# Convolution and whitening on one core: the intermediate tensor stored channel by channel, tiles of four row pairs

## The chip, the cores and the metric

The kernel runs on one core of a Trainium2 chip. The metric is the device time of one execution in microseconds. A core has TensorE (PE, with its weight loads PEld), VectorE (DVE), ScalarE (ACT), GpSimd (POOL) and SyncE (SP), which here issues every DMA; 16 DMA engines move the data between DRAM and the on-chip memory (SBUF). MB below means 1,048,576 bytes where a tile or a channel is meant, and 10^6 bytes in rates.

## The reference

The input x is 4 images of 64 channels of 256 x 256 float32 values. Layer 0 is a long convolution: a filter per channel, the outer product of two 256-long filters that a small sine network makes, is applied in both directions, and x times a bias per channel is added. Layer 1 whitens the channels: it samples every ninth pixel, forms a 64 x 64 covariance, takes its inverse square root by five Newton-Schulz steps and multiplies all centred pixels by it.

```python
hx = _implicit_filter(z, Xw1, ..., t, deltas)      # 256 taps per channel
hy = _implicit_filter(z, Yw1, ..., t, deltas)
k = jnp.transpose(jnp.einsum('ijk,imk->ijmk', hx, hy)[0], (2, 0, 1))
k_f = jnp.fft.rfft2(k, s=(512, 512)) / 512
u_f = jnp.fft.rfft2(x, s=(512, 512))
y = jnp.fft.irfft2(u_f * k_f, s=(512, 512))[..., :256, :256]
x = y + x * bias[:, None, None]
...
x1 = jnp.transpose(x, (1, 0, 2, 3)).reshape(64, -1)
x1_s = x1[:, ::9]
cov = x1_s @ x1_s.T / x1_s.shape[1] + 0.01 * jnp.eye(64)
deconv = _isqrt_newton_schulz(cov, 5)
out = deconv @ (x1 - jnp.mean(x1_s, axis=-1, keepdims=True))
```

## The kernel before

**Stage one, the convolution** (64 channels, the function `channels`, four channels per loop body). A channel of all four images is one 1 MB tile in SBUF: 128 partitions are image rows, and a partition holds, for each image and each of its two blocks of 128 rows (`HB`), one row of 256 values, 2048 in all. A row of one image in both blocks is `IMG` = 512 values. SyncE loads it (`load_x`, line 241) and the filter (`load_hankel`, line 254); TensorE convolves along both axes (lines 654 to 657); VectorE adds the bias term into `y_sb` (line 537). GpSimd masks it and VectorE sums it for the covariance (lines 380 and 547). SyncE stores the channel to the DRAM tensor `y_dram`, named "convolved" (`store_y`, line 263): `y_dram` is laid out by image, row block and channel, so the 2048 values of a partition go out as 8 pieces of 256 values, 1 KB each.

**Between the stages** TensorE forms the covariance (line 703) and the Newton-Schulz steps run on 128 x 128 matrices that hold the 64 x 64 matrix twice, once for each half of the partitions. The result `dmat` serves tiles whose partitions are 64 channels, twice.

**Stage two, the whitening.** `y_dram` is read back in 64 tiles (`TILES`) of 128 partitions x 2048 values. A tile is 8 rows (`TROWS`) of one image in both of its row blocks: partition = row block and channel. `load_tile` (line 295) is one DMA of 128 rows of 8 KB, 128 KB apart in DRAM. TensorE multiplies each 512 columns by `dmat` (line 736), four matmuls in two units of two; ScalarE evicts the first unit (line 461) and VectorE the second (line 632), each 1024 values a partition, into one of four output slots (`O_SLOTS`). `store_tile` (line 301) stores a tile with two DMAs, one for each row block, of 64 partitions and 8 KB each. There are 16 input slots (`T_SLOTS`): 13 tiles are loaded once the last channel is stored, three more after the covariance, and tile t + 16 is loaded when the matmuls of tile t are done. SyncE handles, tile by tile: wait for the matmuls, load tile t + 16, wait for both evictions, store tile t. An eviction waits until the tile that had its slot four tiles earlier has landed in DRAM. All DMAs go through SyncE's queue, in order.

Of the kernel before, what the change touches and what calls it, by code (L numbers as in the profile page):

```python
# [17 lines left out]
F32 = mybir.dt.float32  # L18
# [6 lines left out]
P = 128  # L25
B, C, S = 4, 64, 256
EMB, ORDER = 33, 64
HB = S // P
# [16 lines left out]

UNROLL = 4
X_SLOTS = 4
TROWS = 8
TILES = B * (P // TROWS)
T_SLOTS = 16  # L50
O_SLOTS = 4
UNITS = 2
# [2 lines left out]
def conv_whiten(nc, x, first, hidden, columns, bias, out):  # L55
# [1 line left out]


    g_dram = nc.dram_tensor("filters", [2 * C, GLEN], F32, kind="Internal").ap()
    y_dram = nc.dram_tensor("convolved", [B * HB * C, P * S], F32, kind="Internal").ap()  # L60

    with ExitStack() as ctx:
        def sb(name, shape, dt=F32):
# [18 lines left out]
        at += 2 * PW  # L82
        z_sb = arena[:, at:at + z_cols].rearrange("p (r m) -> p r m", m=ZW)
        mask_scratch = [arena[:, at + k * YW:at + (k + 1) * YW] for k in range(3)]
        TW = TROWS * S

        t_in = [arena[:, k * TW:(k + 1) * TW] for k in range(at // TW)]

# [109 lines left out]
        def bank(k, u):  # L198

            return (k % 2) * 4 + 2 * u  # L200
# [23 lines left out]
        @block.sync  # L224
        def _(sp):
            sp.dma_start(first_sb, first).then_inc(params_loaded, 16)
            sp.dma_start(col[:], columns).then_inc(params_loaded, 16)

            sp.wait_ge(w_zeroed, 1)
            for k in range(2):  # L230
                h = slice(k * ORDER, (k + 1) * ORDER)
                sp.dma_start(w_sb[h, :, h], hidden[h, :].rearrange("p (l n) -> p l n", l=3)
                             ).then_inc(params_loaded, 16)

            def load_x(i, cc, ahead):
                c = channel(i, cc + ahead)
                if not known(i, c):
                    return

                wait(sp, y_done, PAIRS * (c - X_SLOTS) + PAIRS)  # L240
                sp.dma_start(x_sb[(cc + ahead) % X_SLOTS], x[bass.ds(c, 1), :, :].rearrange("o p n -> (o p) n")).then_inc(
                    x_loaded[(cc + ahead) % X_SLOTS], 16)

            def load_hankel(i, cc, ahead):
                c = channel(i, cc + ahead)
                if not known(i, c):
                    return
                k = (cc + ahead) % 2

                wait(sp, flipped, c - 1)  # L250
                wait(sp, t_lo_done, c - 1)

                src = bass.AP(tensor=g_dram.tensor, offset=c * GLEN, ap=[[1, P], [C * GLEN, 2], [1, S]])
                sp.dma_start(hankel[k], src).then_inc(hankel_loaded[k], 16)

            def store_y(i, cc, behind):
                c = channel(i, cc - behind)
                if not known(i, c):
                    return
                k = (cc - behind) % 2  # L260
                wait(sp, y_done, PAIRS * (c + 1))
                dst = bass.AP(tensor=y_dram.tensor, offset=c * P * S, ap=[[S, P], [C * P * S, B * HB], [1, S]])
                sp.dma_start(dst, y_sb[k].rearrange("p (i w) -> p i w", w=S)).then_inc(y_stored[k], 16)

            for c in range(X_SLOTS - 1):
                load_x(0, 0, c)
            sp.dma_start(bias_sb[:], bias.to_broadcast([P, C])).then_inc(bias_loaded, 16)

            sp.wait_ge(filt_ready, 1)
            sp.dma_start(g_dram, filt).then_inc(filt_stored, 16)  # L270
            sp.wait_ge(filt_stored, 16)
            load_hankel(0, 0, 0)
            load_hankel(0, 0, 1)

            def step(i, cc):
                load_hankel(i, cc, 2)
                load_x(i, cc, X_SLOTS - 1)
                store_y(i, cc, 1)

            channels(sp, step)  # L280
            store_y(C // UNROLL - 1, UNROLL, 1)


            for k in range(2):
                sp.wait_ge(y_stored[k], 16 * (C // 2))

            sp.wait_ge(z_done, C - 1)
            sp.wait_ge(z_last_done, PAIRS)
            sp.wait_ge(y_done, PAIRS * C)

            def load_tile(t, k):

                src = bass.AP(tensor=y_dram.tensor, offset=(t - k) * (HB * C * TW) + k * TW,
                              ap=[[P * S, HB * C], [1, TW]])
                sp.dma_start(t_in[k], src).then_inc(t_loaded[k], 16)

            def store_tile(t, k):
                for h in range(HB):
                    dst = bass.AP(tensor=out.tensor, offset=(t - k) * (HB * C * TW) + h * P * S + k * TW,
                                  ap=[[S * S, C], [1, TW]])  # L300
                    sp.dma_start(dst, t_out[k % O_SLOTS][h * C:(h + 1) * C, :]).then_inc(t_stored[k % O_SLOTS], 16)  # L301

            def tile(t, k, j):
                if not isinstance(t, int) or t + T_SLOTS < TILES:

                    sp.wait_ge(t_mm[UNITS - 1], t + 1)
                    load_tile(t + T_SLOTS, k)

                sp.wait_ge(t_act, t + 1)
                sp.wait_ge(t_dve, t + 1)  # L310
                store_tile(t, k)

            for k in range(early):
                load_tile(k, k)

            sp.wait_ge(cov_mm, 1)
            for k in range(early, T_SLOTS):
                load_tile(k, k)
            tile_loop(sp, tile)
            for k in range(O_SLOTS):  # L320
                sp.wait_ge(t_stored[k], 32 * (TILES // O_SLOTS))

# [72 lines left out]
        def _(act):  # L395
# [59 lines left out]
            def tile(t, k, j):  # L455
                act.wait_ge(t_mm[0], t + 1)

                wait(act, t_stored[k % O_SLOTS], stored_before(t, k))
                src = ps[:, bank(k, 0):bank(k, 0) + 2, :].rearrange("p r n -> p (r n)")
                dst = t_out[k % O_SLOTS][:, 0:TW // 2]  # L460
                nc.scalar.activation(dst, src, ACT.Identity, bias=small[:, 6:7]).then_inc(t_act, 1)  # L461

            tile_loop(act, tile)
# [2 lines left out]
        def _(dve):  # L466
# [159 lines left out]
            def tile(t, k, j):  # L626
                dve.wait_ge(t_mm[1], t + 1)

                wait(dve, t_stored[k % O_SLOTS], stored_before(t, k))
                src = ps[:, bank(k, 1):bank(k, 1) + 2, :].rearrange("p r n -> p (r n)")  # L630
                dst = t_out[k % O_SLOTS][:, TW // 2:TW]
                nc.vector.tensor_scalar(dst, src, small[:, 6:7], None, ALU.add).then_inc(t_dve, 1)  # L632

            tile_loop(dve, tile)
# [2 lines left out]
        def _(pe):  # L637
# [89 lines left out]

            def tile(t, k, j):

                pe.wait_ge(t_loaded[k], 16 * (j + 1))  # L730
                for u in range(UNITS):

                    wait(pe, t_dve if u else t_act, t - 1)
                    for r in range(2):
                        row = 2 * u + r
                        last = mm(ps[:, bank(k, u) + r, :], dmat, t_in[k][:, row * IMG:(row + 1) * IMG],  # L736
                                  start=True, stop=True)
                    last.then_inc(t_mm[u], 1)
# [32 lines left out]
```

## Time and profile before

| | us |
|---|---|
| median of 3 runs | 973.43 (973.03 to 973.54) |
| the profiled execution, its own time | 973.54 |
| its span, first to last instruction | 971.7 |
| TensorE busy | 869.6 |
| VectorE, ScalarE, GpSimd busy | 535.5, 335.2, 470.8 |

The page cuts the span into 40 slices of 24.3 us and gives each engine's busy share in tenths, the busy share of the 16 DMA engines, and what they moved. Windows give the same for any stretch, with the clock that TensorE was granted. A DMA share slightly over 1 means that the packets' own times, added up, are a little more than the stretch. The kernel moves 285.9 MB (10^6) in 113,553 packets. The chain of waits follows the work that ended last back to what released it.

### The profile page before, as it was taken

The page shows a single profiled execution, that of the slowest core. Times are in us where ns is not written, and L with a number is a line of the kernel's source. Part 1 is how long each engine was busy: PE and PEld are TensorE (multiplying, and loading weights), DVE is VectorE, ACT ScalarE, POOL GpSimd, SP SyncE. Part 2 cuts the span into 40 slices and gives each one's busy share as a digit, 9 for nine tenths or more (in the row PEclk, how much of TensorE's full clock was granted, in tenths as well). Part 3 has the DMA queues.
Part 4 walks back from the last instruction along what each step waited for, and adds up shares of the span by engine and source line. Part 5 has one row for each costly group of instructions (what it writes and reads, how often), then busy time and mean ns, then how long its engine had stood idle before and what let it go on. Part 6 is the DMA issues. An engine that isn't in the chain of part 4 may idle for free.

```text
span 971.7 us, 16079 instructions
## 1 busy us (share of the span) xinstructions
PE 869.6 (89%) x5904; PEld 723.7 (74%) x5904; DVE 535.5 (55%) x507; ACT 335.2 (34%) x522; POOL 470.8 (48%) x151
## 2 busy tenths in 40 slices
PE   2799999999999999999999999896987777777795
PEld 0799999999999999999999999894432222222242
DVE  4567677677677676776776776702322222222232
ACT  2344444444444444444444444200222222222232
POOL 3387787787787877877877878400000000000000
PEclk9999999999999999999999999996999999999998
DMA  3499989999999999889999888397999999999999
GB/s 138 104 261 241 262 270 231 276 244 250 266 239 273 256 243 271 244 250 277 239 256 279 221 276 240 130 404 294 375 426 426 425 426 425 426 427 426 425 330 294
DMA packets 113553, 285.90 MB, mean 294 GB/s; under 512 B 6875, under 2 KB 88956, under 8 KB 88956
## 3 DMA queue, kind: packets, MB, share of 16 engines
q1 hardware_dynamic: 113532, 285.62, 91.0%
q8 instruction: 13, 0.21, 0.1%
q14 instruction: 8, 0.07, 0.0%
HBM read 151.18 MB, written 134.41 MB: 294 GB/s over the span
## 4 chain that ended last, share of the span: by engine, by line
PE 72%; DMA 21%; DVE 4%; SPq 1%; ACT 1%; issue 1%; DVEq 0%; ACTq 0%
PE ps L657 23%; DMA out<-arena 19%; PE ps L654 13%; PE ps L655 13%; PE ps L656 12%; PE ps L736 7%; PE ps L703 3%; DVE arena L632 1%; SPq L301 1%; DMA arena<-x 1%; ACT arena L461 0%; DMA block_space<-filters 0%; PE ps L644 0%; PE ps L718 0%; PE ps L722 0%
## 5 line engine op out<-in xcount | busy, mean ns | idle before, releaser
L380 POOL TENSOR_TENSOR arena<-arena,mask 128x2048 f32<-128x2048 f32 x63 | 311.5, 4945 | 126.1 <-DVE arena L537 126.1
L632 DVE TENSOR_SCALAR arena<-ps,small 128x1024 f32<-128x1024 f32 x64 | 82.2, 1284 | 207.4 <-PE ps L736 129.9
L657 PE MATMUL ps<-t_f,v_f 128*128 128x128 f32 x1024 | 196.3, 273 | 0.0
L657 PE MATMUL ps<-t_f,arena 128*128 128x128 f32 x1024 | 196.2, 273 | 0.0
L736 PE MATMUL ps<-arena 128*128 128x512 f32 x352 | 160.8, 605 | 38.3 <-ACT arena L461 38.0
L654 PE MATMUL ps<-t_hi,x_hi 128*128 128x256 f32 x512 | 186.8, 365 | 8.7 <-DVE t_lo L522 8.7
L654 PE MATMUL ps<-t_hi,v_hi 128*128 128x256 f32 x512 | 186.2, 364 | 0.0
L537 DVE SCALAR_TENSOR_TENSOR arena<-arena,bias_sb,ps 128x1024 f32<-128x1024 f32 x128 | 163.9, 1280 | 35.7 <-PE ps L657 31.5
L425 ACT COPY v_f<-ps 128x512 f32<-128x512 f32 x128 | 75.1, 587 | 258.4 <-PE ps L657 258.4
L736 PEld LDWEIGHTS ps<-arena 128*128 128x128 f32 x352 | 64.8, 191 | 133.4 <-issue 92.5
L512 DVE TENSOR_TENSOR v_lo<-ps,v_hi 128x512 fp32r<-128x512 f32 x128 | 87.8, 686 | 133.7 <-ACT v_hi L427 133.7
L340 POOL TENSOR_TENSOR x_lo<-arena,x_hi 128x1024 fp32r<-128x1024 f32 x64 | 152.5, 2384 | 13.2 <-ACT x_hi L418 13.2
L657 PEld LDWEIGHTS ps<-t_f,v_f 128*128 128x128 f32 x1024 | 158.0, 190 | 0.0
L657 PEld LDWEIGHTS ps<-t_f,arena 128*128 128x128 f32 x1024 | 156.5, 190 | 0.0
L461 ACT ACTIVATE arena<-ps,small 128x1024 f32<-128x1024 f32 x64 | 71.3, 1114 | 231.0 <-DMA out<-arena 199.9
L547 DVE TENSOR_REDUCE arena<-arena 128x2088 f32 (+1 forms) x63 | 146.3, 2323 | 0.0
L656 PE MATMUL ps<-t_hi,v_lo 128*128 128x256 f32 x512 | 144.5, 282 | 0.0
L655 PE MATMUL ps<-t_lo,x_hi 128*128 128x256 f32 x512 | 144.0, 281 | 0.0
L655 PE MATMUL ps<-t_lo,v_hi 128*128 128x256 f32 x512 | 143.8, 281 | 0.0
L656 PE MATMUL ps<-t_hi,x_lo 128*128 128x256 f32 x512 | 143.0, 279 | 0.0
L654 PEld LDWEIGHTS ps<-t_hi,x_hi 128*128 128x128 f32 x512 | 98.4, 192 | 9.4 <-issue 9.4
L655 PEld LDWEIGHTS ps<-t_lo,x_hi 128*128 128x128 f32 x512 | 98.7, 193 | 0.0
(99 smaller groups left out, 871.6 us busy)
## 6 DMA issues: line engine op xcount, KB each, us to landing
arena<-x SPq DMA_DIRECT2D x64, 1024.0 KB, 8.7
convolved<-arena SPq DMA_DIRECT2D x64, 1024.0 KB, 10.8
out<-arena SPq DMA_DIRECT2D x128, 512.0 KB, 15.2
arena<-convolved SPq DMA_DIRECT2D x44, 1024.0 KB, 19.1
block_space<-filters SPq DMA_DIRECT2D x64, 256.0 KB, 14.0
t_in_own<-convolved SPq DMA_DIRECT2D x8, 1024.0 KB, 19.3
filter_space<-convolved SPq DMA_DIRECT2D x4, 1024.0 KB, 19.7
block_space<-convolved SPq DMA_DIRECT2D x4, 1024.0 KB, 19.7
```

The costliest lines, as they stand in the source:

```text
L340: nc.gpsimd.tensor_tensor(x_lo[k][:], row_block_0((cc + ahead) % X_SLOTS), x_hi[k][:].bitcast(F32), ALU.subtract).then_inc(x_lo_done, 1)
L380: nc.gpsimd.tensor_tensor(masked[k][:, :, 0:S], y_sb[k].rearrange("p (i w) -> p i w", w=S), mask[:].rearrange("p (i w) -> p i w", w=S), AL ...
L425: nc.scalar.copy(v_f32[pair][:], ps_v[pair][:, :, S:2 * S])
L512: nc.vector.tensor_tensor(v_lo[pair][:], ps_v[pair][:, :, 0:S], v_hi[pair][:].bitcast(F32), ALU.subtract).then_inc(v_lo_done, 1)
L537: nc.vector.scalar_tensor_tensor(y_sb[cc % 2][:, half], x_sb[cc % X_SLOTS][:, half], bias_sb[:, bass.ds(c, 1)], ps_y[pair].rearrange("p a ...
L547: nc.vector.tensor_reduce(z_of(bass.ds(c, 1)).rearrange("p r j o -> p r (j o)"), masked[(cc - behind) % 2].rearrange("p i w -> p (i w)").r ...
L632: nc.vector.tensor_scalar(dst, src, small[:, 6:7], None, ALU.add).then_inc(t_dve, 1)
L654: mm(wide, hi[:, im, cols], t_hi[k][:, f, :], start=True, stop=False)
L655: mm(wide, hi[:, im, cols], t_lo[k][:, f, :], start=False, stop=False)
L656: mm(wide, lo[:, im, cols], t_hi[k][:, f, :], start=False, stop=False)
L657: last = mm(o[:, im, m * S + P:(m + 1) * S], block1[:, im, cols], t_f32[k][:, f, :], start=False, stop=True)
L736: last = mm(ps[:, bank(k, u) + r, :], dmat, t_in[k][:, row * IMG:(row + 1) * IMG], start=True, stop=True)
```

## The change

The number of tiles, their size and the arithmetic stay. `y_dram` becomes `[C, P, B * IMG]`, the layout that a channel has in SBUF: a channel is 1 MB in one piece and a partition's 2048 values are 8 KB in one piece. A tile of stage two is now 4 rows of two images in both row blocks: partition = image and channel. `load_tile` becomes two DMAs, one for each image of the pair, of 64 channels x 4 rows x 512 values (2 KB pieces; channels are 1 MB apart). `store_tile` stays two DMAs, now one for each image, of 64 channels x 2 row blocks x 1024 values (4 KB pieces). The two evictions read as before and write each row's two blocks to different places of the output slot, in runs of 256 values. TensorE waits for twice the count on a tile's semaphore.

```diff
-TROWS = 8
-TILES = B * (P // TROWS)
+TROWS = 4
+TILES = PAIRS * (P // TROWS)
...
-    y_dram = nc.dram_tensor("convolved", [B * HB * C, P * S], F32, kind="Internal").ap()
+    y_dram = nc.dram_tensor("convolved", [C, P, B * IMG], F32, kind="Internal").ap()
...
-        TW = TROWS * S
+        TW = TROWS * IMG
...
-                dst = bass.AP(tensor=y_dram.tensor, offset=c * P * S, ap=[[S, P], [C * P * S, B * HB], [1, S]])
-                sp.dma_start(dst, y_sb[k].rearrange("p (i w) -> p i w", w=S)).then_inc(y_stored[k], 16)
+                sp.dma_start(y_dram[bass.ds(c, 1), :, :].rearrange("o p n -> (o p) n"), y_sb[k]).then_inc(y_stored[k], 16)
...
             def load_tile(t, k):
-                src = bass.AP(tensor=y_dram.tensor, offset=(t - k) * (HB * C * TW) + k * TW,
-                              ap=[[P * S, HB * C], [1, TW]])
-                sp.dma_start(t_in[k], src).then_inc(t_loaded[k], 16)
+                for b in range(2):
+                    src = bass.AP(tensor=y_dram.tensor,
+                                  offset=(t - k % PAIRS) * (TROWS * B * IMG // PAIRS) + (k % PAIRS * 2 + b) * IMG,
+                                  ap=[[P * B * IMG, C], [B * IMG, TROWS], [1, IMG]])
+                    sp.dma_start(t_in[k][b * C:(b + 1) * C, :].rearrange("c (r n) -> c r n", r=TROWS),
+                                 src).then_inc(t_loaded[k], 16)
 
             def store_tile(t, k):
-                for h in range(HB):
-                    dst = bass.AP(tensor=out.tensor, offset=(t - k) * (HB * C * TW) + h * P * S + k * TW,
-                                  ap=[[S * S, C], [1, TW]])
-                    sp.dma_start(dst, t_out[k % O_SLOTS][h * C:(h + 1) * C, :]).then_inc(t_stored[k % O_SLOTS], 16)
+                for b in range(2):
+                    dst = bass.AP(tensor=out.tensor,
+                                  offset=(t - k % PAIRS) * (TROWS * S // PAIRS) + (k % PAIRS * 2 + b) * C * S * S,
+                                  ap=[[S * S, C], [P * S, HB], [1, TROWS * S]])
+                    sp.dma_start(dst, t_out[k % O_SLOTS][b * C:(b + 1) * C, :].rearrange(
+                        "c (h n) -> c h n", h=HB)).then_inc(t_stored[k % O_SLOTS], 16)
...
-                src = ps[:, bank(k, 0):bank(k, 0) + 2, :].rearrange("p r n -> p (r n)")
-                dst = t_out[k % O_SLOTS][:, 0:TW // 2]
+                src = ps[:, bank(k, 0):bank(k, 0) + 2, :].rearrange("p r (h w) -> p r h w", h=HB)
+                dst = t_out[k % O_SLOTS].rearrange("p (h r w) -> p r h w", h=HB, r=TROWS)[:, 0:2]
...
-                pe.wait_ge(t_loaded[k], 16 * (j + 1))
+                pe.wait_ge(t_loaded[k], 32 * (j + 1))
```

VectorE's eviction is changed as ScalarE's, for rows 2 and 3 of the tile.

The order of SyncE's DMAs at the end of stage one and the start of stage two, before ("convolved" is `y_dram`; a shape is what one DMA moves; the last rows are the first tile of the loop):

```order
61 L263 DMA convolved<-arena 128x8x256 [waits y_done] x4
62 L295 DMA arena<-convolved 128x2048 [waits z_last_done,z_done,y_done,y_stored1,y_stored0]
63 L295 DMA arena<-convolved 128x2048 x7
68 L295 DMA arena<-convolved 128x2048 [waits cov_mm]
69 L295 DMA arena<-convolved 128x2048 x2
70 L295 DMA arena<-convolved 128x2048 [waits t_mm1]
71 L301 DMA out<-arena 64x2048 [waits t_dve,t_act]
72 L301 DMA out<-arena 64x2048
```

And after the change (the store's shape is that of the DRAM side, 64 channels x 2 row blocks merged to 128 rows):

```order
61 L262 DMA convolved<-arena 128x2048 [waits y_done] x4
62 L296 DMA arena<-convolved 64x4x512 [waits z_last_done,z_done,y_done,y_stored1,y_stored0]
63 L296 DMA arena<-convolved 64x4x512 x15
68 L296 DMA arena<-convolved 64x4x512 [waits cov_mm]
69 L296 DMA arena<-convolved 64x4x512 x5
70 L296 DMA arena<-convolved 64x4x512 [waits t_mm1]
71 L296 DMA arena<-convolved 64x4x512
72 L304 DMA out<-arena 128x1x1024 [waits t_dve,t_act]
73 L304 DMA out<-arena 128x1x1024
```

Each tile load is two DMAs where there was one; waits and their order are as before.

## Rows read from the trace of the kernel before

**Rows 1.** The page's 40 slices of 24.3 us: busy tenths, DMA share, rate.

```profile
PE   2799999999999999999999999896987777777795
DMA  3499989999999999889999888397999999999999
GB/s 138 104 261 241 262 270 231 276 244 250 266 239 273 256 243 271 244 250 277 239 256 279 221 276 240 130 404 294 375 426 426 425 426 425 426 427 426 425 330 294
```

**Rows 2.** Windows: stretch, length, busy PE, PEld, DVE, ACT, POOL; clock; DMA share; GB/s.

```profile
100.00:300.00 200.00, 200.00 (x1737) 200.00 (x1735) 146.45 (x131) 87.50 (x152) 157.68 (x43) 1.00 0.95 254
680.00:700.00 20.00, 20.00 (x48) 8.84 (x47) 6.41 (x5) 5.57 (x5) 0.00 (x0) 1.00 0.95 360
730.00:900.00 170.00, 127.49 (x277) 49.55 (x276) 44.94 (x35) 39.01 (x35) 0.00 (x0) 1.00 1.01 426
925.00:965.00 40.00, 36.65 (x86) 15.96 (x84) 15.29 (x12) 13.26 (x12) 0.00 (x0) 1.00 0.99 318
668.00:672.00 4.00, 2.65 (x9) 1.93 (x8) 1.07 (x4) 0.00 (x0) 0.00 (x0) 0.50 1.01 422
672.00:678.00 6.00, 5.31 (x11) 2.49 (x10) 0.51 (x2) 1.02 (x1) 0.00 (x0) 0.64 0.10 40
```

**Rows 3.** Waits in 730 to 900 us: waiter, releaser, us in total, times, longest.

```profile
ACT arena L461 <- DMA out<-arena: 132.9, 35, 3.9
```

**Rows 4.** The chain that ended last: start us, us, what.

```profile
627.62 27.81 PE ps L703 x232
...
673.52 22.26 PE ps L736 x48
...
904.67 17.63 DMA out<-arena
...
923.65 38.02 PE ps L736 x88
```

**Rows 5.** Short windows, for the price of packets.

```profile
405.00:406.00 1.00, 1.00 (x11) 1.00 (x10) 1.00 (x2) 0.57 (x2) 0.00 (x0) 1.00 1.08 384
414.00:415.00 1.00, 1.00 (x11) 1.00 (x10) 1.00 (x1) 0.79 (x2) 0.00 (x0) 1.00 1.04 373
628.00:630.00 2.00, 2.00 (x14) 2.00 (x13) 1.85 (x2) 0.00 (x0) 0.00 (x0) 0.64 1.04 346
27.00:28.00 1.00, 0.00 (x0) 0.00 (x0) 0.97 (x2) 0.00 (x0) 0.00 (x0) 1.00 0.96 95
940.00:945.00 5.00, 5.00 (x13) 2.28 (x12) 1.76 (x2) 1.67 (x2) 0.00 (x0) 1.00 1.03 292
```

**Rows 6.** SyncE's issues in order: start us, us of these issues, line, count.

```profile
631.15 4.12 SPq L295 DMA_DIRECT2D arena<-convolved  x8
...
636.81 5.42 SPq L295 DMA_DIRECT2D t_in_own<-convolved  x2
655.44 23.52 SPq L295 DMA_DIRECT2D arena<-convolved  x4
```

**Rows 7.** Groups by line: shapes and count | busy us, mean ns | idle before.

```profile
L512 DVE TENSOR_TENSOR v_lo<-ps,v_hi 128x512 fp32r<-128x512 f32 x128 | 87.8, 686 | 133.7 <-ACT v_hi L427 133.7
L632 DVE TENSOR_SCALAR arena<-ps,small 128x1024 f32<-128x1024 f32 x64 | 82.2, 1284 | 207.4 <-PE ps L736 129.9 <-DMA out<-arena 77.5
L522 DVE TENSOR_TENSOR t_lo<-block_space,t_hi 128x512 fp32r<-128x512 f32 x64 | 43.8, 685 | 0.1
...
L461 ACT ACTIVATE arena<-ps,small 128x1024 f32<-128x1024 f32 x64 | 71.3, 1114 | 231.0 <-DMA out<-arena 199.9 <-PE ps L736 31.0
```

**Rows 8.** The page's DMA issues: count, KB each, median us to landing.

```profile
convolved<-arena SPq DMA_DIRECT2D x64, 1024.0 KB, 10.8
out<-arena SPq DMA_DIRECT2D x128, 512.0 KB, 15.2
```

More of the change, by code:

```diff
@@ L629, in tile @@
                 wait(dve, t_stored[k % O_SLOTS], stored_before(t, k))
-                src = ps[:, bank(k, 1):bank(k, 1) + 2, :].rearrange("p r n -> p (r n)")
-                dst = t_out[k % O_SLOTS][:, TW // 2:TW]
+                src = ps[:, bank(k, 1):bank(k, 1) + 2, :].rearrange("p r (h w) -> p r h w", h=HB)
+                dst = t_out[k % O_SLOTS].rearrange("p (h r w) -> p r h w", h=HB, r=TROWS)[:, 2:4]
                 nc.vector.tensor_scalar(dst, src, small[:, 6:7], None, ALU.add).then_inc(t_dve, 1)
```

## The prediction, made before the changed kernel had run

> **What bounds the kernel now.** I read the page's 40 slices first, to find the stages [rows 1]. Up to slice 26 TensorE stands at 9 tenths and the DMA engines move some 250 GB/s; from slice 30 TensorE falls to 7 and the DMA rate is flat at 426 GB/s. So there are two kernels in one, and the change touches both. The windows [rows 2] put numbers on it. In 100 to 300 us, in the convolution, TensorE is busy 200.00 us of 200: nothing else can set the end there, though the DMA share is 0.95. In 730 to 900 us, in the whitening, TensorE is busy 127.49 of 170 us and the DMA share is 1.01: the 16 DMA engines are full (the share counts what packets took, so 1.01 is "never idle"). The waits of that stretch agree: ScalarE waits 132.9 us for stores of earlier tiles to land [rows 3]. The chain of waits shows where this bound starts and ends [rows 4]. TensorE's covariance run follows the last convolution work at 627.62; from 673.52 on tiles are made at TensorE's pace for a while; then come DMA pieces, the last of them at 904.67 for 17.63 us; and from 923.65 there are 38.02 us of matmuls without a gap, 88 records, 8 a tile, so the last 11 tiles run at 3.46 us each by TensorE again. The middle runs at 4.92 us a tile: 2 x 1.049 MB, in and out, by 426 GB/s.
>
> **The store of the convolved channels (line 263).** It stays one DMA of 1 MB per channel, but its pieces grow from 1 KB to 8 KB, 64 packets per DMA engine becoming 8. To price packets I need the time that one takes on an engine: 16 engines times bytes times share, divided by the rate. For 8 KB packets the full stretch gives 16 x 8192 x 1.01 / 426 = 310.7 ns [rows 2]. For 1 KB packets I take three stretches in which almost only line 263's packets run [rows 5]: 405 to 406 us gives 16 x 1024 x 1.08 / 384 = 46.1 ns, 414 to 415 us gives 45.7, 628 to 630 us (the last store alone, before any tile is loaded) gives 49.3. The mean is 47.0. So the store costs 64 x 47.0 = 3.01 us of each engine now and 8 x 310.7 = 2.49 us after: 0.5 us of DMA time less per channel. It is worth nothing: TensorE without a gap is the cover, and had it a gap, 0.5 us per channel is the most that could come of it. At the very end of the stage the last such store lands 0.5 us earlier and the first tile loads start that much earlier, but TensorE needs until 673.52 before it can use a tile [rows 4, 6], so that is hidden too.
>
> **The load of a tile (line 295).** 1 MB in 128 rows of 8 KB becomes two DMAs of 64 partitions by 4 rows of 2 KB, so 8 packets per engine become 32. No row shows a 2 KB packet, so I bound it: at the 8 KB rate a load stays at 2.49 us of engine time, at the 1 KB rate it takes 64 x 47.0 = 3.01 us, +0.52. Between them I lay a straight line, a fixed part and a part per byte: (310.7 - 47.0) / 7168 bytes is 0.0368 ns a byte, and the fixed part is 47.0 - 37.7 = 9.3 ns. A 2 KB packet then takes 84.7 ns, a load 32 x 84.7 = 2.71 us, +0.22 us. I choose the line because both its ends are this kernel's own SBUF-DRAM traffic with full queues.
>
> **The store of a tile (line 301).** Two DMAs remain, now one per image and not one per row block; pieces shrink from 8 KB to 4 KB, 8 packets per engine and tile become 16. The same line gives 160.0 ns each, 2.56 us, +0.074 us.
>
> **The sum.** In the saturated middle a tile costs one load and one store, 0.298 us of engine time more, 0.295 at the share of 1.01. How many tiles pay it? All 64 tiles are loaded, but 16 of them ahead of the stage. They are done by 672 us: the rate is 422 GB/s up to there and 40 after it [rows 2]. The next load is the fourth of a group of issues that ends at 655.44 + 23.52 = 679.0 [rows 6], so it is issued at about 678.6. 16 x 0.22 = 3.6 us more fit into these 6.6 us; without that cover they would be added. The last 11 tiles' stores run under TensorE's 3.46 us a tile, and 2.56 us fit. So 48 loads pay, and with them about 48 stores (64 less the last 11 and the few of the opening, give or take 4, 0.3 us). 48 x 0.295 = **14.2 us**. With the dearest reading of the 1 KB packet (49.3 ns) the sum is 18.1, with the cheapest (45.7) 11.9; with loads and stores both at the 1 KB rate it would be 2 x 0.52 x 48 = 50, with both at the 8 KB rate 0. I take 14.2, since the mean of three readings carries it. The profiled execution took 973.54 us, with a span of 971.7; its median over three runs is 973.43, 0.11 less. 973.54 + 14.2 - 0.11 = **987.6 us**.
>
> The trace has 9.3 ns fixed per packet [rows 2, 5]; the Trainium skill has less. "DMA: Bandwidth & Descriptors", section "Why small descriptors are slow (HBM only)", names a fixed overhead of about 3 cycles per packet beside 32-byte beats. At the page's 850 MHz that is an estimate of 3.5 ns, and the sum by it would be 48 x (24 + 8) x 3.5 ns = 5.4 us, a time near 979 (the third rival's milder case). The trace's 46 to 49 ns for 1 KB do not agree with the 41.2 ns that the page's rule makes, and the sum goes by the trace.
>
> **Parts with a price of nothing.** ScalarE's and VectorE's evictions (lines 461 and 632) write the same 1024 values a partition, now in runs of 256 values that hop. No row has such a write. The nearest is a hopping read: VectorE's line 522 reads backwards at 685 ns, and line 512, flat and of equal size, takes 686 [rows 7]. If it did cost something, ScalarE at 1114 ns and VectorE at 1284 ns have 3.46 us a tile even where TensorE sets the pace. Matmuls keep their number and form, and TensorE waits for one semaphore with twice the count. **SyncE's queue** gets a third more to do at each tile: four issues in place of three. Eight loads took 4.12 us to issue [rows 6], 0.5 each, so a tile's issues are about 2 us in 5.2, and nothing else stands in that queue. But the queue's depth is in packets: by 642.2 us SyncE had issued 13 loads, when about (642.2 - 632) / 2.46 = 4 had been moved, so some 9 x 8 = 72 packets per engine were held, an estimate from [rows 6]. After the change a tile is 48 packets, so only 1.5 tiles are ahead, some 8 us, and SyncE will stand blocked in its issues. Behind it are the store of the same tile and the next tile's load; ScalarE and VectorE wait for the stores. It costs nothing while each engine still has those 8 us queued, since the next tile's wait conditions are met long before. The price if that fails is in the first rival.
>
> **Rivals.** *First, loads in halves collide.* Each load DMA now fills 64 partitions, as each store DMA already drains 64. For it: where stores run alone on short queues, packets get slow: 940 to 945 us has a share of 1.03 at only 292 GB/s, 925 to 965 us 0.99 at 318, and the stage's opening, 680 to 700 us, 0.95 at 360 [rows 2, 5]. Against it: in 730 to 900 us the same half-wide stores, mixed with full loads, run at 426. If the loads ran at 292 / 1.03 = 283 GB/s all through, each would take 3.70 us, 1.24 more than its 2.46 of today, 48 x 1.24 = 59.5 and 3.5 for the stores: 1036 us. If it happens only while queues are short, the opening's shortfall of 20 us x (426 - 360) / 426 = 3.1 us comes a second time: 991, within my forecast. It decides from the point where the engines stay in step with each other after the opening. The Trainium skill speaks for this one: "SBUF — State Buffer", section "Door 1: The DMA port swizzle (why `[64,N]` ≈ `[32,N]`)", has 64 neighbouring partitions reach half of the 16 ports. By it a half-wide transfer alone would run at about 218 GB/s, 4.8 us a load, an estimate that leads to 1090; the full stretch at 426 with half-wide stores in it does not agree as long as the mix is steady.
>
> *Second, reads from few places in DRAM are slow.* The partitions of a load now start 1 MB apart, four rows each, and all engines read addresses that differ only in high bits. For it: the filter reads, which all come from a table of 0.2 MB, ran at 95 GB/s at a share of 0.96 in 27 to 28 us, 165 ns for a 1 KB packet [rows 5]. Against it: today's tile loads step 128 KB and line 263's writes step 8 MB between images, both at full speed. At 165 ns a load would be 32 x 165 = 5.3 us, +136 us and 3.5 for the stores, 1113 us; I hold small losses likelier, 5 to 15 us on top of the forecast. The Trainium skill, "DMA: Bandwidth & Descriptors", section "Latency and other measured facts", has copies whose rows lie 512 KB apart run at 207 GB/s and 2 MB apart at 164, where 214 is full rate. Ours lies between, so by the page 4 to 40 us on top; no tile load of today starts its rows that far apart.
>
> *Third, packets cost less, down to no change.* If the fixed part of a packet vanishes where reads and writes are both queued, a tile still takes 4.92 us and the time is 973.4; if a third of it stays, 14.2 / 3 = 4.7 us more, 978.2. For it: the shares are rounded and the line has one point at its lower end. Against it: the readings at 405 and 414 us are from mixed queues as well.
>
> *Fourth, faster.* The third, and with it the opening without its collisions, as halves of loads and stores fit between each other: 3.1 us less, 970.3. It decides only if packets cost nothing extra and the 0.95 share at 360 GB/s of the opening comes from the mix of full and half DMAs.
>
> **How the numbers follow.** Forecast, packets priced by the line, 981 to 994: 0.64. Collisions 0.12 (up to 1036), slow reads 0.07 (up to 1113), packets at a third of the price 0.06, no change 0.07, faster 0.04. Outside 978 to 1001 lie the last two, 0.11, and about half of collisions and slow reads, 0.09, so that is the range. A measurement of this kernel can tell 0.2%, 1.95 us, from no change: slower by more 0.89, the same 0.07, faster 0.04.
>
> **What would show it.** Right: the middle of the whitening stage at a share of 1.01 and about 2.10 MB / 5.22 us = 402 GB/s; stores that land sooner than the 15.2 us of now [rows 8] and SyncE's issues longer; a last run of 11 tiles at 3.46 us; the convolution unchanged to the microsecond. Wrong: a share of 1 at under 390 GB/s (a rival of slow loads; if the opening alone is slow, the mild form), or a share under 0.95 in the middle (queues run dry, a term that I priced at nothing), or loads of the first 16 tiles that reach past 678 us.

## The result, and the profile after

The changed kernel takes 1017.51 us (median of 4), against 973.48 us before. One of its runs, 1034.51, fell into a slower state; ratios, here and below, leave such runs out, medians contain them. The ratio of the two kernels is 1.0425, with a 95% interval of 1.0364 to 1.0487: 41 us slower, where 14 were forecast, and outside the forecast's range of 978 to 1001. The other runs of the changed kernel, the profiled one among them, lie between 1010.50 and 1020.12, those of before between 973.03 and 975.77. The profile after is of a run of 1010.50 us with a span of 1008.6, 36.9 longer than before.

The page's slices of the changed kernel, as [rows 1] of before:

```profile
PE   1799999999999999999999998966467777777796
...
DMA  3588888888888888888878873999999999999999
GB/s 140 112 255 272 240 254 263 262 244 251 272 255 248 253 271 246 253 257 269 241 254 262 263 247 125 211 229 224 325 413 413 410 414 409 413 408 408 413 337 301
```

A slice is 25.2 us here, so the 26th starts near 630 us, as the 27th did before. Four slices from the 26th on run at 211, 229, 224 and 325 GB/s, where the kernel before had 404, 294, 375 and 426 from its 27th on, and then a flat 408 to 414 follows. The windows of the changed kernel put numbers on it (columns as in [rows 2]):

```profile
100.00:300.00 200.00, 200.00 (x1737) 200.00 (x1736) 146.16 (x132) 87.50 (x152) 157.20 (x43) 1.00 0.84 255
640.00:700.00 60.00, 48.50 (x222) 32.63 (x221) 11.37 (x30) 4.83 (x6) 0.00 (x0) 0.86 1.07 229
700.00:720.00 20.00, 3.39 (x4) 1.51 (x5) 1.28 (x1) 1.11 (x1) 0.00 (x0) 0.52 1.06 275
720.00:740.00 20.00, 13.69 (x29) 5.18 (x27) 4.05 (x4) 3.55 (x4) 0.00 (x0) 0.96 1.04 382
740.00:940.00 200.00, 145.38 (x312) 56.64 (x312) 49.88 (x39) 43.25 (x39) 0.00 (x0) 0.99 1.04 411
```

The convolution is as it was, TensorE busy 200.00 of 200 us; its DMA share fell from 0.95 to 0.84, which buys nothing, as forecast. From 740 us on the stage runs near its forecast. The loss lies between: for 60 us and more the DMA engines count as full (1.07) and move 229 GB/s. Nothing but tile loads is under way there (in the trace's records of single packets, the first store's start at 710.09 us), and [rows 2] have 422 at 668 to 672 us for the same work.

SyncE's issues of the changed kernel show how long the loads hold it (start us, us of these issues; L296 is a load, L304 a store):

```profile
631.03 22.28 SPq L296 DMA_DIRECT2D arena<-convolved  x16
...
667.03 9.74 SPq L296 DMA_DIRECT2D t_in_own<-convolved  x4
676.81 18.70 SPq L296 DMA_DIRECT2D arena<-convolved  x8
695.61 3.26 SPq L304 DMA_DIRECT2D out<-arena  x2
```

The eight loads of 676.81 are the last six of the 16 first tiles and the two of the loop's first; only when the queue has taken them, at 695.61, is the first tile stored. Before, that was 680.07. The chain of waits of the changed kernel:

```profile
673.96 18.97 PE ps L740 x40
692.93 0.39 SPq L296
693.36 2.15 SPq L296
695.61 2.12 SPq L304
...
948.96 12.07 DMA out<-arena
961.11 1.12 ACT arena L465
962.37 38.02 PE ps L740 x88
```

After five tiles, 40 matmul records, the chain passes to SyncE. An eviction needs a free output slot, so it waits for the first stores to land. First come ScalarE's waits in 690 to 740 us (columns as in [rows 3]), then TensorE's first matmuls behind its gap, with the idle time before them in brackets:

```profile
ACT arena L465 <- DMA out<-arena: 46.4, 5, 26.4
```

```profile
716.61 6.06 PE L740 MATMUL ps<-arena 128*128 128x512 f32 x8 [20.27 <-ACT arena L465]
```

Before, ScalarE's longest such wait in 680 to 740 us was 4.6 us. At the end of the chain stands the same TensorE run as in [rows 4], 38.02 us for 11 tiles, but from 962.37 instead of 923.65. That start is a good ruler, since the run behind it has the same length in every version: the changed kernel is 38.7 us late there.

### The profile page after: what moved, and what is told of

It is laid out like the page before. It is cut to its first block, busy times and chain, and to the rows that moved or that the text cites. A ratio compares the mean times of both kernels' runs of the same rounds, so it can differ in the third digit from the quotient of the medians.

```text
span 1008.6 us, 16207 instructions
## 1 busy us (share of the span) xinstructions
PE 874.8 (87%) x5904; PEld 725.3 (72%) x5904; DVE 535.5 (53%) x507; ACT 335.2 (33%) x522; POOL 470.8 (47%) x151
## 4 chain that ended last, share of the span: by engine, by line
PE 69%; SPq 18%; DMA 6%; issue 2%; DVE 2%; ACT 1%; DVEq 0%; ACTq 0%
PE ps L661 22%; PE ps L658 12%; PE ps L659 12%; SPq L296 12%; PE ps L660 12%; PE ps L740 7%; SPq L304 6%; DMA out<-arena 5%; PE ps L707 3%; DMA arena<-x 1%; DMA block_space<-filters 0%; ACT arena L465 0%; PE ps L648 0%; PE ps L722 0%; PE ps L726 0%
## 5 line engine op out<-in xcount | busy, mean ns | idle before, releaser
L740 PE MATMUL ps<-arena 128*128 128x512 f32 x352 | 167.0, 624 | 63.7 <-ACT arena L465 63.4
L740 PEld LDWEIGHTS ps<-arena 128*128 128x128 f32 x352 | 66.9, 198 | 162.9 <-issue 117.5
## 6 DMA issues: line engine op xcount, KB each, us to landing
out<-arena SPq DMA_DIRECT2D x128, 512.0 KB, 10.4
```

## The experiments

Four questions: is it the width of the loads or their small pieces; where in the stage is it lost; why are half-wide loads slow; and what do small pieces cost alone. Ratios are to the kernel before on the same chip. Where a load becomes several DMAs, the count that TensorE waits for is changed with it. Each profile is of one run, and the kernel before alone has spans from 969.9 to 977.0 us in these rounds, so differences of a few us are read from the ratios.

**Halves without small pieces, e1.** The kernel before, with two half-wide loads a tile.

```diff
-                sp.dma_start(t_in[k], src).then_inc(t_loaded[k], 16)
+                for h in range(HB):
+                    src = bass.AP(..., offset=... + h * C * P * S + k * TW, ap=[[P * S, C], [1, TW]])
+                    sp.dma_start(t_in[k][h * C:(h + 1) * C, :], src).then_inc(t_loaded[k], 16)
```

> The kernel before with one edit: each tile load is two DMAs of 64 partitions by 8 KB in place of one of 128; layout, piece sizes and bytes are those of before. Theory H (two half-wide loads in a row make the 16 DMA engines work the same half of the partitions in step, at about half rate, until the stores break the step): the first 16 tiles load at about 230 GB/s instead of 423, their end moves from 672 to about 704, the middle of the whitening is at 426 again, and the time is near 1000 (990 to 1015), that is the changed kernel less the 14 us of smaller pieces. Rival P (small pieces, or channels 1 MB apart, make the loads slow): no change, 973.5, the first tiles at 423 GB/s.

Measured: 1008.29 us, ratio 1.0351 (1.0319 to 1.0383). Its windows:

```profile
640.00:700.00 60.00, 50.75 (x229) 33.84 (x228) 11.36 (x30) 4.83 (x6) 0.00 (x0) 0.83 1.02 223
740.00:900.00 160.00, 118.78 (x251) 46.14 (x251) 39.80 (x31) 34.55 (x31) 0.00 (x0) 0.98 1.01 421
```

Pieces of 8 KB, 128 KB apart, as before, and yet 223 GB/s. Halving the loads alone brings 34 of the 41 us; small pieces and the distance of 1 MB are not needed for the slow rate.

**Small pieces without halves, e3.** The changed kernel with one load of 128 partitions.

```diff
-                for b in range(2):
-                    ... ap=[[P * B * IMG, C], [B * IMG, TROWS], [1, IMG]])
+                src = bass.AP(..., ap=[[P * B * IMG // 2, 2 * C], [B * IMG, TROWS], [1, IMG]])
+                sp.dma_start(t_in[k].rearrange("c (r n) -> c r n", r=TROWS), src).then_inc(t_loaded[k], 16)
```

> The changed kernel with tile loads as one DMA of 128 partitions by 4 rows of 2 KB, 512 KB apart; it reads the right number of bytes in the right pieces but mixes rows of channels, so what the whitening computes is not the reference's. Stores as in the changed kernel (halves, 4 KB pieces). Theory H: no halves on the load side, so the first tiles load at about 387 GB/s (84.7 ns a packet) and the time is near 987. Rival P, in its form that 2 KB pieces are slow to read: the first tiles at about 230 GB/s and over 1010. If only the step of 1 MB were the cause, it would be fast here too, and the first run (e1) tells that apart.

Measured: 980.44 us, ratio 1.0064 (1.0041 to 1.0086). Its windows, and its last TensorE run:

```profile
640.00:655.00 15.00, 15.00 (x137) 15.00 (x136) 0.00 (x0) 0.00 (x0) 0.00 (x0) 1.00 1.05 387
740.00:900.00 160.00, 116.36 (x253) 45.13 (x252) 41.09 (x32) 35.67 (x32) 0.00 (x0) 1.00 1.04 414
```

```profile
930.49 38.02 PE ps L738 x88
```

The first tiles come at 387 GB/s. By the prediction's formula that is 16 x 2048 x 1.05 / 387 = 88.9 ns a packet, 5% above the line's 84.7. The run of the last 11 tiles starts 6.8 us later than before: that is the price of all small pieces together. The rest, some 32 us, is the halves'. A tile of the middle takes 2.10 MB / 414 = 5.07 us in place of 4.92, and 48 times the difference is about the same 7 us.

**Number of DMAs or width, e7.** The kernel before, each load cut in two by columns: 128 partitions by 4 KB, twice.

```diff
+                for h in range(2):
+                    src = bass.AP(..., offset=... + h * (TW // 2), ap=[[P * S, HB * C], [1, TW // 2]])
+                    sp.dma_start(t_in[k][:, h * (TW // 2):(h + 1) * (TW // 2)], src).then_inc(t_loaded[k], 16)
```

> The kernel before with each tile load in two DMAs of 128 partitions by 4 KB (left and right half of the columns). It has the number and the size of DMAs of e1_before_half_loads, but each DMA is full width. If the width of a DMA is what costs: the first 16 tiles at 410 to 423 GB/s and 974 to 978 us. If it is the number of DMAs, or their size of 512 KB: 222 GB/s and about 1008.

Measured: 977.12 us, ratio 1.0017 (1.0002 to 1.0032), and

```profile
640.00:655.00 15.00, 15.00 (x136) 15.00 (x136) 0.00 (x0) 0.00 (x0) 0.00 (x0) 1.00 1.03 412
```

412 GB/s with as many DMAs of the same 512 KB as e1 had. The width is what costs.

**Where, e8 and e9.** Half-wide loads for the first 16 tiles only, and for the 48 of the loop only.

```diff
-                load_tile(k, k)
+                load_tile(k, k, True)                      # e8; False in e9
...
-                    load_tile(t + T_SLOTS, k)
+                    load_tile(t + T_SLOTS, k, False)       # e8; True in e9
```

> The kernel before with half-wide loads for the first 16 tiles only; the 48 loads of the loop are full width. If the loss falls ahead of the first stores: 16.8 MB at 222 in place of 423 GB/s take 36 us more, of which 6.6 are hidden, so 1003 (998 to 1008). If half-wide loads cost as much in the loop, this run has only a part of it, under 990.

> The complement: the first 16 tiles are loaded full width, the 48 of the loop in halves. If half-wide loads are slow only while nothing but half-wide loads is queued: 973 to 980, with 420 to 426 GB/s in the middle. If they are slow throughout: 1000 and more.

Measured: e8 1002.12 us, ratio 1.0284 (1.0251 to 1.0317); e9 987.85 us, 1.0094 (1.0060 to 1.0127). The windows of e9:

```profile
640.00:655.00 15.00, 15.00 (x137) 15.00 (x136) 0.00 (x0) 0.00 (x0) 0.00 (x0) 1.00 1.01 424
...
690.00:700.00 10.00, 10.00 (x25) 4.45 (x24) 3.08 (x3) 2.23 (x2) 0.00 (x0) 1.00 1.00 304
700.00:710.00 10.00, 6.60 (x15) 2.39 (x13) 1.96 (x2) 1.81 (x2) 0.00 (x0) 1.00 1.03 338
710.00:720.00 10.00, 7.95 (x14) 3.27 (x15) 1.89 (x2) 1.53 (x2) 0.00 (x0) 0.83 1.00 313
720.00:740.00 20.00, 12.43 (x23) 4.72 (x22) 3.85 (x3) 3.34 (x3) 0.00 (x0) 0.87 1.02 345
740.00:900.00 160.00, 119.86 (x259) 46.59 (x258) 41.09 (x32) 35.67 (x32) 0.00 (x0) 0.99 1.01 424
```

Of e1's 34 us, 28 come with the first 16 tiles, where nothing but half-wide loads is queued, and 9 with the opening of the loop, where 304, 338, 313 and 345 GB/s stand for the 406, 429, 424 and 427 of the kernel before in the same windows. (The two add up to a little more than e1.) After 740 us half-wide loads and stores together reach 424. e9's expected 973 to 980 missed the opening.

e8 also shows on which path the loss reaches the stores. It issues its first store at 682.27 us, only 2.2 us later than the kernel before, and still loses 28 us. Its chain has

```profile
682.84 33.66 DMA out<-arena
```

The store was issued in time and landed 33.66 us later, behind the loads that stood ahead of it in SyncE's queue. ScalarE's longest wait for it is 26.1 us, against 26.4 in the changed kernel, where the store was issued 13 us later, and TensorE starts again at 717.84 us, against 716.61. So SyncE's late issue adds little: the store waits for the loads, in the queue or ahead of it.

**Why halves are slow: a delay for 8 engines, e2, e2b, e2d, e2e.** The idea was that all 16 engines work on one half of the partitions at a time, and that a lag of half a tile for 8 of them would set the groups on different halves. A copy in DRAM ahead of the loads was to make the lag.

```diff
+            lag_src = bass.AP(tensor=x.tensor, offset=0, ap=[[9216, 8], [1, 9216]])     # e2; [[10240, 8], [1, 9216]] in e2d
+            sp.dma_start(lag_dram, lag_src).then_inc(lag_done, 16)
             for k in range(early):
                 load_tile(k, k)
```

> The changed kernel plus one DMA ahead of the tile loads: a DRAM to DRAM copy of 8 rows of 36 KB, meant to keep 8 of the 16 engines busy for about one half load (32 KB a engine) longer than the others; everything else as in the changed kernel. Theory H: the two groups of engines are then half a tile apart, so they work on different halves; the first 16 tiles load at about 390 GB/s and the time is near 988, the sum of the packet prices. Rival P: small pieces or the step of 1 MB are the cause, the rate stays at 230 GB/s and the time at 1011 to 1020.

> As the run before, but the rows of the copy are 72 KB, twice as long, so that the 8 engines lag by about a whole tile (both halves). Theory H: the groups work on the same half again, one tile apart; the first tiles load at about 230 GB/s once both groups are at it and the time is 1005 to 1020. Rival R (any copy ahead of the loads disturbs the step, the length of the lag does not matter): as with the single lag, near 988. Rival P: 1011 to 1020, the same as H here.

> The changed kernel plus the copy of 8 rows of 36 KB ahead of the tile loads, now with a gap of 4 KB after each row in source and destination: without the gap it had been cut into 16 equal pieces of 18 KB, one for each engine, and so had delayed all 16 alike. Theory H: if the 8 rows keep to 8 engines, these start half a tile (about 1.3 us) later than the other 8 and the two groups fill different halves from then on: the first 16 tiles at about 390 GB/s, the time near 981 (what full-width loads gave) to 988. Rival Q (the halves are slow for another reason than being in step, such as a limit of a 64-partition transfer itself): 230 GB/s and 1001 to 1020 as before.

> The same with rows of 68 KB, about twice the lag, a whole tile. Theory H: the two groups meet on the same half again, one tile apart, and the first tiles come at about 230 GB/s, the time 1001 to 1020, unless 68 KB misses the whole tile so far that a part of the lag stays (then in between). Rival R (any unequal delay cures it): near 985. Rival Q: 1001 to 1020.

Measured: e2 1011.14 us, ratio 1.0345 (1.0286 to 1.0405), and e2b 1014.66, 1.0365 (1.0320 to 1.0411); e2d 1026.79, ratio 1.0549 (1.0518 to 1.0580), and e2e 1023.18, 1.0507 (1.0482 to 1.0531). e2 and e2b say little, since their copy went out as 16 pieces, all of them under way together. In e2d it went out as 8 pieces, and its windows are

```profile
635.00:640.00 5.00, 5.00 (x47) 5.00 (x46) 0.00 (x0) 0.00 (x0) 0.00 (x0) 1.00 1.04 237
640.00:645.00 5.00, 5.00 (x47) 5.00 (x46) 0.00 (x0) 0.00 (x0) 0.00 (x0) 1.00 1.07 227
645.00:650.00 5.00, 5.00 (x47) 5.00 (x47) 0.00 (x0) 0.00 (x0) 0.00 (x0) 1.00 1.06 224
```

The 390 GB/s that theory H expected did not come; the changed kernel itself has 230, 234 and 230 in these windows. But the lag was shorter than meant. In the packet records the first load packet of e2d starts at 634.39 us, and the pieces of the copy end between 634.77 and 635.49: at most 1.1 us, where half a tile at 229 GB/s takes 2.3 us. e2e's lag was no longer, its first load packet at 634.58 and the last end of a piece at 635.67. So a lag of about 1 us does not help, and theory H is neither shown nor refuted by these runs. Both kernels are 8 to 12 us slower than the changed one, more than the copy's 2.3 us; a part lies after 740 us, where e2d moves 390 GB/s up to 900 us and e2e 401. Why is open.

**Two queues, e4.** The second image's halves of the first 13 tiles come from ScalarE's queue.

```diff
+            for k in range(early):
+                src = bass.AP(...)     # the second image's half
+                act.dma_start(t_in[k][C:2 * C, :].rearrange("c (r n) -> c r n", r=TROWS),
+                              src).then_inc(t_loaded[k], 16)
             act.wait_ge(filt_zeroed, 2)
```

> The changed kernel, but of the first 13 tiles the second image's half is loaded from ScalarE's DMA queue, the first image's from SyncE's; all other DMAs as in the changed kernel. Theory H: each DMA engine then has packets of both halves to take in turn, so the halves are in use together whatever the step: the first 13 tiles at 350 to 390 GB/s, the time 980 to 992. A risk to the time, not to the rate: ScalarE can be held in its issues and start the square roots of the Newton-Schulz steps late, a few us. Rival Q: 230 GB/s and over 1000.

Measured: 997.07 us, ratio 1.0197 (1.0141 to 1.0253), and

```profile
640.00:655.00 15.00, 15.00 (x137) 15.00 (x136) 0.00 (x0) 0.00 (x0) 0.00 (x0) 1.00 1.06 354
```

The same half-wide loads of 2 KB pieces, 354 in place of the changed kernel's 233 GB/s in this window. So a half-wide load is not slow by itself: with both halves on offer at every moment it comes within 9% of full width (387). That it is slow when only its half is on offer agrees with this; the same half from both queues, which would tell it from a gain of a second queue as such, was not run. The rate came as expected, the time missed the expected 980 to 992. The three tiles after the 13th come from one queue again (218 GB/s in 680 to 690 us), and the opening is slow (299 in 690 to 700 us); what each costs was not measured.

**Which 64 partitions, f1 and f2.** The kernel before with the first 16 tiles cut in three.

```diff
+                for lo, hi in ((32, 96), (96, 128), (0, 32)):      # f1; ((0, 64), (64, 96), (96, 128)) in f2
+                    src = bass.AP(..., offset=... + lo * P * S + k * TW, ap=[[P * S, hi - lo], [1, TW]])
+                    sp.dma_start(t_in[k][lo:hi, :], src).then_inc(t_loaded[k], 16)
```

> The kernel before, the first 16 tiles loaded in three DMAs each: partitions 32 to 95 (64 of them), 96 to 127, 0 to 31; the loop's loads full width. What decides the rate of a 64-partition load: its width, or which 64 partitions? Theory W (any 64-partition load runs at about half rate, narrower ones at that or less): 222 GB/s or less in 640 to 655 us, as with halves. Theory S (partitions 32 to 95 reach all of the 16 ports of the memory, 0 to 63 only 8, after the Trainium skill, SBUF - State Buffer, Door 1): by the rows the middle DMA is moved at 423 GB/s and the two narrow ones at 212, together 1.24 + 2.48 = 3.72 us a tile, 283 GB/s, and a time between 974 and 1002, near 987.

> The same three sizes cut as 0 to 63, 64 to 95, 96 to 127. Theory S: all three reach 8 ports only, 222 GB/s, 1002 us; it is the control for the number of DMAs in f1. Theory W: the same 222 as f1. If this one is as fast as f1, the cut into three is what matters and both fall.

Measured: f1 995.45 us, f2 1002.02 (two runs each, ratios 1.0203 and 1.0270), where theory S gave 987 and 1002. The same window of f1 and then of f2:

```profile
640.00:655.00 15.00, 15.00 (x137) 15.00 (x136) 0.00 (x0) 0.00 (x0) 0.00 (x0) 1.00 1.01 246
```

```profile
640.00:655.00 15.00, 15.00 (x137) 15.00 (x136) 0.00 (x0) 0.00 (x0) 0.00 (x0) 1.00 1.01 220
```

Equal widths, equal sizes, and 12% between them (5 to 10% in 660 to 690 us, 234 to 240 against 217 to 223): where the cuts lie matters, which a rule of width alone (W) does not allow. But 246 is well below the 283 of theory S. The packet records show that the middle DMA is not at full rate. An 8 KB packet takes 312 ns on average in 640 to 655 us of the kernel before; of f1's 448 there, half of which should be the middle DMA's, 53 took under 345 ns, and from 655 to 680 us none took under 400. f2 has none under 490. What slows the middle DMA is open.

**Small stores alone, e6.** The kernel before with the changed kernel's stores.

```diff
-                for h in range(HB):
-                    dst = bass.AP(..., ap=[[S * S, C], [1, TW]])
+                for b in range(2):
+                    dst = bass.AP(..., ap=[[S * S, C], [P * S, HB], [1, TW // 2]])
```

> The kernel before with the tile stores of the changed kernel: 64 partitions by two pieces of 4 KB, to the addresses that the changed kernel writes (so rows land in the wrong place), loads as before. By the straight line of the prediction 0.074 us a tile, 3.5 us in all: 977. With e3_after_full_width_2k (both sides small, 980.4) as the total, half the line's price would leave 1.7 us: 975 to 976.

Measured: 975.73 us, ratio 1.0009 (0.9993 to 1.0026), and 423 GB/s in 740 to 900 us, where before has 426. Pieces of 4 KB cost at most 2.5 us.

**No half-wide DMA at all, c1.** If halves cost, the kernel before has some to shed as well: its stores. With partition = channel and row block, in this order, the 128 rows of a tile are evenly spaced in the output, and one DMA stores it.

```diff
-                for h in range(HB):
-                    dst = bass.AP(tensor=out.tensor, offset=(t - k) * (HB * C * TW) + h * P * S + k * TW,
-                                  ap=[[S * S, C], [1, TW]])
-                    sp.dma_start(dst, t_out[k % O_SLOTS][h * C:(h + 1) * C, :]).then_inc(t_stored[k % O_SLOTS], 16)
+                dst = bass.AP(tensor=out.tensor, offset=(t - k) * (HB * C * TW) + k * TW,
+                              ap=[[P * S, HB * C], [1, TW]])
+                sp.dma_start(dst, t_out[k % O_SLOTS]).then_inc(t_stored[k % O_SLOTS], 16)
...
-                mm(ps[:, 3, 0:P], tm, zz[:], start=True, stop=True).then_inc(n_mm, 1)
+                    mm(ps[:, 3, 0:P], tm, paired(zz[:]), start=True, stop=True).then_inc(n_mm, 1)   # last step
```

> A version of the kernel before that has no half-wide DMA in the whitening at all: partitions are channel and row block in that order (they were row block and channel), so that a tile of 8 rows is loaded by one DMA of 128 rows of 8 KB and stored by one DMA of 128 rows of 8 KB. The channel store becomes two DMAs of 128 x 4 x 1 KB, and the last Newton-Schulz product is written in the new order of channels at no extra matmul; one more small matmul stands behind the covariance. Theory H: the opening of the whitening, which moved 360 GB/s over 20 us in the kernel before, comes near 420, worth 2 to 3 us, less 0.3 for the added matmul: 970 to 972, with a share of about 1.01 at the end's PE-paced rate. Rival: the opening is paced by TensorE's 3.46 us a tile and the four output slots, and nothing is gained: 973 to 975.

Measured: 969.48 us, ratio 0.9941 (0.9924 to 0.9959). It beats both kernels, by 5.8 us of the one before, but not by the mechanism expected. The opening did rise, to 426 GB/s in 690 to 700 us from 406, but the last run of TensorE starts where it did. Chain, then two windows of c1:

```profile
923.64 38.02 PE ps L752 x88
961.66 0.02 issue
961.68 1.28 DVE arena L641
```

```profile
925.00:945.00 20.00, 20.00 (x48) 8.93 (x47) 8.06 (x7) 7.66 (x7) 0.00 (x0) 1.00 0.91 381
945.00:965.00 20.00, 16.64 (x39) 7.03 (x37) 7.22 (x6) 5.58 (x5) 0.00 (x0) 1.00 0.74 303
```

The last eviction ends at 962.96 in both (961.69 + 1.28 before), and from there c1's span has 4.4 us left, 967.4 - 962.96, where the kernel before has 8.7. That is the whole 4.3 us between the two profiled spans. Before, 945 to 965 us shows the same 303 GB/s at a share of 0.99, with half-wide stores; here it is 0.74. An 8 KB packet takes 424 ns on average in this stretch before and 317 in c1: the last full-width store meets engines that are partly idle, where the half-wide ones had been queueing.

## Why the prediction was wrong

**The bound of the convolution, and the channel store: right.** TensorE is busy 200.00 of 200 us, and the covariance run starts at 628.05 us, where it was 627.62. The store's saving was sized at half: the share falls by 0.11 of 200 us, in which 21.7 channels pass (1737 matmul records at 80 a channel), so 1.0 us a channel and not 0.5. It changes nothing in the time, since TensorE is the cover.

**The price of small pieces: right by the packet, too dear by the tile.** In 760 to 860 us of the changed kernel a 2 KB packet takes 84.7 ns on average and a 4 KB packet 159.5; the line gave 84.7 and 160.0. But the sum turned packets into time at a share of 1.01, 402 GB/s, and the changed kernel moves 411 and e3 414, at 1.04: more of the packets overlap. The term of 14.2 us measures 6.8 on the ruler of e3's last run, and 6.2 us by e3's ratio. That is nearer to the third rival's milder form, 4.7 us, than to the forecast.

**The step that failed** is the cover of the first 16 tiles: "They are done by 672 us", and "16 x 0.22 = 3.6 us more fit into these 6.6 us." That priced their packets and not their width. At 229 GB/s, 16.8 MB take 73 us instead of 40, until about 704 us. Of the 33 us more, 6.6 are covered and some 27 are left; e8 measures 28. The first stores wait in the queue behind these loads. The opening of the loop adds 9 (e9). The prediction's own sign of being wrong, "loads of the first 16 tiles that reach past 678 us", is the one that came.

**The first rival named the cause, and had it in the wrong place.** I looked for colliding halves in the loop, all through (1036) or in its opening (991), because the rows had half-wide DMAs only there, as stores. The stretch ahead of it has nothing but loads, so all of it is half-wide now, and the queues are long there, where the rival's milder form asked for short ones. The direction was forecast right, from the packets, but only some 7 of the 41 us came from them. I also held against the rival that the mix of 730 to 900 us runs at 426. After the change it runs at 411, not far from it. But a mix with another kind of traffic is evidence for a mix only. The Trainium skill's "SBUF — State Buffer", section "Door 1: The DMA port swizzle (why `[64,N]` ≈ `[32,N]`)", gives about 218 GB/s for a transfer that reaches 8 of the 16 ports. The runs whose first tiles come in such loads alone nearly agree: 220 to 233 GB/s in 640 to 655 us. The prediction cited it for any 64 neighbouring partitions, where the page has it for 0 to 63 and 64 to 127, the halves in use here, and gave it too little. By its rule f1 should reach 283, and 246 does not agree in full.

**Slow reads at the price named, packets for nothing, and faster did not come:** e3 reads 2 KB pieces, 512 KB apart, at 387 GB/s, and e1 is slow at 8 KB pieces and 128 KB. Half-wide loads 1 MB apart are no slower than those 128 KB apart (233 and 223 GB/s in 640 to 655 us); full-width loads 1 MB apart were not run. e3's ratio lies clear of 1.

**SyncE's queue** was said to cost nothing while packets are queued. In the middle that holds: issues of a load pair take some 3 us, the share stays at 1.04, stores land after 10.4 us (median) and not 15.2. In the first 16 tiles SyncE stands in its issues until 695.61, which makes the first store 15 us late, but that is not where the loss comes from: e1 and e8 issue theirs at 682.89 and 682.27 and lose 34 and 28 us.

**Open** is how the halves come to run at half rate. That all engines work on one half at a time fits e1, e7 and e4 but was not shown: the lags of e2d and e2e were too short to test it, and f1's middle DMA is slower than the ports allow. The trace does not name the engine of a packet. Open is also why mixed half-wide loads and stores reach 424 GB/s in one stretch (e9 after 740 us) and 304 to 345 in another (before it).

## What to carry to other kernels

Keep DMAs between DRAM and SBUF at 128 partitions, and where a layout forces halves, look for stretches in which nothing else is queued: there two half-wide loads in a row moved 223 GB/s for 422. The stretch right behind it deserves a look as well. If the data order allows it, put the index that is evenly spaced in DRAM over the partitions (channel before row block here), so that one DMA covers all of them; that gave the fastest kernel of these runs. A load that is "hidden" under other work deserves the rate of its own stretch, at its own widths, before its cover is trusted.

## What was not expected

Pieces of 2 and 4 KB cost little where loads and stores mix: 411 to 414 GB/s for 426 with 8 KB. With 4 KB pieces at full width, loads alone move 412 (e7). Two queues with one half each move 354 for 233. A store that is issued 13 us later need not land later, when what it waits for is the queue at the DMA engines (e8 and the changed kernel). And the place of the last store counts by its width: 4.4 us from the last eviction to the end at full width, 8.7 as two halves.
